# Local attention layers: stacked score operands and a new order of each engine's round

**Trace summary.** How to read it: one execution, slowest core, us unless ns; L and a number is a source line. 1 busy time by engine, 2 the same in 40 slices (tenths; PEclk the granted TensorE clock), 3 DMA queues, 4 the chain that set the end, 5 groups by cost and what they waited for, 6 DMA issues and landing times. The chain is left out here.

```text
span 6481.6 us, 108848 instructions
## 1 busy us (share of the span) xinstructions
PE 6166.7 (95%) x41920; PEld 3444.3 (53%) x42112; DVE 5091.6 (79%) x10817; ACT 3803.7 (59%) x6226; POOL 1699.0 (26%) x1259
## 2 busy tenths in 40 slices
PE   6999999999999999999999799999899899999899
PEld 2333333333333333333233688888788688888788
DVE  5877888877888878888886788888666788888666
ACT  1666665666656666656666566666333566666332
POOL 3011000001000100000000577777100577777111
PEclk7999999999999999999999899999999899999999
DMA  2001101111001110010000100000100100000111
GB/s 84 21 29 34 33 16 40 31 29 36 21 30 31 34 32 26 21 37 21 16 16 19 39 15 13 15 14 10 28 11 4 34 15 14 13 15 9 54 50 43
DMA packets 161677, 170.60 MB, mean 26 GB/s; under 512 B 26844, under 2 KB 146436, under 8 KB 161156
## 3 DMA queue, kind: packets, MB, share of 16 engines
q1 hardware_dynamic: 161156, 163.62, 8.9%
HBM read 104.04 MB, written 41.94 MB: 23 GB/s over the span
## 5 line engine op out<-in xcount | busy, mean ns | idle before, releaser
L533 ACT ACTIVATE a_pr<-a_w 128x1024 f32<-128x1024 f32 x2048 | 2078.4, 1024 | 1145.4 <-PE a_w L421 825.8
L637 DVE TENSOR_REDUCE a_mx<-a_b 128x1 f32<-128x512 f32 x2688 | 1740.2, 685 | 326.5 <-PE a_b L405 307.4
L405 PE MATMUL a_b<-a_kp,a_qp 96*128 96x512 bf16 x4096 | 1445.2, 387 | 111.7 <-DVE a_mx L637 48.6
L421 PE MATMUL a_w<-a_qp,a_kp 99*128 99x512 bf16 x4096 | 1225.3, 380 | 33.7 <-ACT a_pr L533 33.6
L635 DVE CUSTOM_DVE_ANT_0 a_junk<-a_b,a_gw 128x512 bf16<-128x512 f32 x1408 | 965.7, 686 | 246.6 <-PE a_b L405 206.9
L452 PE MATMUL a_po<-a_pr,a_v 128*17 128x512 f32 x8192 | 1067.8, 594 | 0.5 <-ACT a_pr L533 0.5
L405 PEld LDWEIGHTS a_b<-a_kp,a_qp 96*128 96x128 bf16 x4096 | 335.3, 97 | 1255.5 <-issue 701.1
L1378 POOL TENSOR_TENSOR l_p<-l_p,l_rc 128x512 f32<-128x512 f32 (+1 forms) x512 | 632.5, 1254 | 450.8 <-DVE l_rc L1291 450.8
L1185 ACT ACTIVATE l_p<-l_S,l_nm 128x256 f32<-128x256 f32 (+1 forms) x1024 | 467.8, 466 | 457.8 <-DVE l_nm L1283 457.6
L421 PEld LDWEIGHTS a_w<-a_qp,a_kp 99*128 99x128 bf16 x4096 | 388.3, 98 | 521.3 <-ACT a_pr L533 110.8
L1034 PE MATMUL l_G<-l_wqkv,l_hT 128*128 128x512 f32 x2304 | 606.9, 408 | 22.0 <-DVE l_wqkv L1323 9.5
(11 more groups left out here) (163 smaller groups left out, 8222.0 us busy)
## 6 DMA issues: line engine op xcount, KB each, us to landing
a_qp<-q_parts SPq DMA_DIRECT2D x384, 64.0 KB, 2.3
a_kp<-k_parts SPq DMA_DIRECT2D x384, 64.0 KB, 2.2
a_xc<-in_x SPq DMA_DIRECT2D x32, 512.0 KB
l_tab<-in_rotary SPq DMA_DIRECT2D x128, 128.0 KB, 2.1
q_parts<-a_stage SPq DMA_DIRECT2D x32, 384.0 KB, 2.5
k_parts<-a_stage SPq DMA_DIRECT2D x32, 384.0 KB, 2.6
x<-a_xc SPq DMA_DIRECT2D x16, 512.0 KB, 2.9
f_xo<-x SPq DMA_DIRECT2D x16, 512.0 KB
```

Of the source, the lines that this page charges most:

```text
L405: eng.matmul(bk, qp[s][0:96, qb * 128:qb * 128 + 128], kp[s][0:96, c * 512:c * 512 + 512], start=True, stop=True).then_inc(full, 1)
L421: m = eng.matmul(wide[u][:, c * 512:c * 512 + 512], kp[s][0:99, kb * 128:kb * 128 + 128], qp[s][0:99, u * 1024 + c * 512:u * 1024 + c * 51 ...
L533: eng.activation(pr[(2 * n + u) % NP][:, :], wide[u][:, :], ACT.Exp, scale=0.25).then_inc(s_exp[u], 1)
L637: t = eng.tensor_reduce(mx[g % 2][:, qb, c:c + 1], banks[i], X, ALU.max)
```

**Old kernel.**

| what | before |
|---|---|
| median of 3 runs | 6487.56 us (6486.48 to 6488.9) |
| profiled execution, its own time | 6483.36 us |
| its span | 6481.6 us |
| TensorE busy | 6166.7 us (95%) |
| VectorE busy | 5091.6 us (79%) |
| ScalarE busy | 3803.7 us (59%) |
| GpSimd busy | 1699.0 us (26%) |
| moved by DMA | 170.60 MB, 26 GB/s |

**Reference program.**

```python
h = shift_token(x)                         # half of the channels, one token later
q, k, v = split(h @ wqkv)                  # 8 heads of 64
q, k = l2norm(q) * q_scale, l2norm(k) * k_scale
q, k = rotary_xpos(q, k)
sim = einsum('bhwid,bhwjd->bhwij', 8 * q, k)   # 128 queries x 256 keys in a window
attn = softmax(where(mask, -big, sim))
o = einsum('bhwij,bhwjd->bhwid', attn, v)
x = x + o @ wo
```

**Patch.** q and k are first split into high and low parts in one buffer each. SyncE then issues ten DMA transfers a tile (each 64 rows of 2 KB) that stack the parts on the 128 rows: `qs` holds the high part of a head's q over its low part, `kh` the high part of k twice, `kl` the low part of k over zeros. A pair's scores are then, after the mask, four products of 256 columns (two heads, `kh` and `kl`; both key windows in one product) instead of six. The keys' windows lie in three slots, so for some tiles the two halves of a score row are exchanged (`place`). The output projection puts the high and low halves of `wo` side by side: four products of 512 columns and four of 256 instead of twelve of 256, and VectorE adds two halves. All four copies of turned probabilities are ScalarE's. `hT` and `oT` have one buffer instead of two. Each engine's loop has a new order; GpSimd's normalisations move one round later.

```diff
-    hT = [[sb(f"hT{i}{k}", [128, 256], F32R) for k in range(2)] for i in range(2)]
+    hT = [sb(f"hT{k}", [128, 256], F32R) for k in range(2)]
...
+    qs = [sb(f"qs{i}", [128, 2, 4, 128], F32R) for i in range(2)]
+    kh, kl = (sb(n, [128, 2, 3, 4, 128], F32R) for n in ("kh", "kl"))
...
+            if pos(t, pair) > 2:
+                pe.wait_ge(s_exp, pos(t, pair) - 2)
...
-            for k in ([0, 1] if w else [1]):
-                for x, y in PASSES:
-                    m = eng.matmul(z[:, :, k, :], qT[t % 2][x][:, pair * 128:pair * 128 + 128], kT[(t - 1 + k) % 3][y][:, pair, :, :],
+            pe.wait_ge(s_qs[t % 2], 64 * (t // 2 + 1))
+            pe.wait_ge(s_ks[t % 3], 96 * (t // 3 + 1))
+            slots = [t % 3] if not w else [0, 2] if t % 3 == 0 else [t % 3 - 1, t % 3]
+            step = slots[-1] - slots[0] or 1
+            for x in (kh, kl):
+                for h in range(2):
+                    m = eng.matmul(z[:, h, 0:2, :] if w else z[:, h, 1, :], qs[t % 2][:, h, pair, :],
+                                   x[:, h, slots[0]:slots[-1] + 1:step, pair, :] if w else x[:, h, slots[0], pair, :],
...
-            for x, z in PASSES:
-                for c in range(4):
-                    m = eng.matmul(G[1][:, 0:D], oT[t % 2][x][:, c * 128:c * 128 + 128], wo[z][:, c, :], start=i == 0, stop=i == 11)
+            for c in range(4):
+                eng.matmul(G[1][:, :], oT[0][:, c * 128:c * 128 + 128], wo[:, c, :, :].rearrange("p z n -> p (z n)"),
...
+            for c in range(4):
+                m = eng.matmul(G[1][:, 0:D], oT[1][:, c * 128:c * 128 + 128], wo[:, c, 0, :], start=False, stop=True, skip_group_check=True)
...
# TensorE's round
+            for i in range(3):
+                on(qkv, n, i)
+            on(qk_T, n - 1, 0)
+            on(sim, n - 2, 0)
+            on(p_T, n - 3, 0)
+            on(p_T, n - 3, 1)
+            on(qk_T, n - 1, 1)
+            on(sim, n - 2, 1)
+            on(out, n - 4)
+            on(sim, n - 2, 2)
+            on(p_T, n - 3, 2)
+            on(p_T, n - 3, 3)
+            on(x_T, n + 1)
+            on(sim, n - 2, 3)
+            for pair in range(4):
+                on(pv, n - 3, pair)
...
# ScalarE's round
+            on(qkv, n, 0)
+            on(qkv, n, 1)
+            on(squares, n)
+            on(qkv, n, 2)
+            on(qk_hi, n - 1, 0)
+            on(p_T, n - 3, 0)
+            on(p_T, n - 3, 1)
+            on(qk_hi, n - 1, 1)
+            on(sim, n - 2, 0)
+            on(sim, n - 2, 1)
+            on(p_T, n - 3, 2)
+            on(p_T, n - 3, 3)
+            on(sim, n - 2, 2)
+            on(x_hi, n + 1)
+            on(sim, n - 2, 3)
+            on(o_hi, n - 3)
...
# VectorE's round
+            on(recip, n - 3, 3)
+            on(scale, n - 1)
+            on(o_lo, n - 4)
+            on(rotate, n)
+            on(rotate_half, n, 0)
+            on(qk_lo, n - 1, 0)
+            on(sim, n - 2, 0)
+            on(rotate_half, n, 1)
+            on(qk_lo, n - 1, 1)
+            on(sim, n - 2, 1)
+            on(lengths, n)
+            on(recip, n - 2, 0)
+            on(sim, n - 2, 2)
+            on(out, n - 4)
+            on(recip, n - 2, 1)
+            on(x_lo, n + 1)
+            on(sim, n - 2, 3)
+            on(recip, n - 2, 2)
...
# GpSimd's round
+            for pair in range(4):
+                on(normalise, n - 3, pair)
+            on(scale_table, n + 1)
+            on(lengths, n)
...
# SyncE
+        def stack(t, n):
+
+            sp.wait_ge(s_kl if n else s_ql, t + 1)
+            if t > 1:
+                sp.wait_ge(s_sim, 4 * (t - 2) + 4)
+            for h in range(2):
+                rows = slice(64 * h, 64 * h + 64)
+                if n:
+                    s = t % 3
+                    for r in range(2):
+                        eng.dma_start(kh[64 * r:64 * r + 64, h, s, :, :].bitcast(F32), kT[0][rows, :, :].bitcast(F32)).then_inc(s_ks[s], 16)
+                    eng.dma_start(kl[0:64, h, s, :, :].bitcast(F32), kT[1][rows, :, :].bitcast(F32)).then_inc(s_ks[s], 16)
+                else:
+                    for r in range(2):
+                        eng.dma_start(qs[t % 2][64 * r:64 * r + 64, h, :, :].bitcast(F32), qT[r][rows, :, :].bitcast(F32)).then_inc(s_qs[t % 2], 16)
```

More of the change, by code:

```diff
@@ L940, in causal @@
     return np.concatenate([m, m], 1).astype(np.float32)
-SIM_PAIRS, NORM_PAIRS = (1, 0, 2, 3), (0, 2, 1, 3)
 SHIFT = 16 * 3
@@ L959, in local_layer @@
     wq = [sb(f"wqkv{i}", [128, 2, 3 * HL * DL], F32R) for i in range(2)]
-    wo = [sb(f"wo{i}", [128, 4, D], F32R) for i in range(2)]
+    wo = sb("wo", [128, 4, 2, D], F32R)
     tab = [sb(f"tab{i}", [128, 2, 2, DL]) for i in range(3)]
@@ L963, in local_layer @@
     ident, identb = sb("ident", [128, 128]), sb("identb", [128, 128], BF16)
-    mask = sb("mask", [128, 512], BF16)
+    mask = [sb(f"mask{i}", [128, 2, 2, 128], BF16) for i in range(2)]
     nh = sb("nh", [128, 16])
     sh = [sb(f"sh{i}", [128, 4, 128]) for i in range(2)]
-    hT = [[sb(f"hT{i}{k}", [128, 256], F32R) for k in range(2)] for i in range(2)]
+    hT = [sb(f"hT{k}", [128, 256], F32R) for k in range(2)]
     qk = sb("qk", [128, 2, HL, DL])
@@ L972, in local_layer @@
     ss, ri = [sb(f"ss{i}", [128, 16]) for i in range(2)], [sb(f"ri{i}", [128, 16]) for i in range(2)]
-    qT = [[sb(f"qT{i}{k}", [128, 512], F32R) for k in range(2)] for i in range(2)]
-    kT = [[sb(f"kT{i}{k}", [128, 4, 2, 128], F32R) for k in range(2)] for i in range(3)]
+    qT, kT = [sb(f"qT{k}", [128, 4, 128], F32R) for k in range(2)], [sb(f"kT{k}", [128, 4, 128], F32R) for k in range(2)]
+    qs = [sb(f"qs{i}", [128, 2, 4, 128], F32R) for i in range(2)]
+    kh, kl = (sb(n, [128, 2, 3, 4, 128], F32R) for n in ("kh", "kl"))
     v = [sb(f"v{i}", [128, HL * DL]) for i in range(5)]
@@ L978, in local_layer @@
     pT = [sb(f"pT{i}", [128, 2, 2, 128]) for i in range(4)]
-    oT = [[sb(f"oT{i}{k}", [128, 512], F32R) for k in range(2)] for i in range(2)]
+    oT = [sb(f"oT{k}", [128, 512], F32R) for k in range(2)]
     G = [ph.ps(f"G{i}", [128, 512]) for i in range(2)]
@@ L986, in local_layer @@
     mask32, wraw = sq[:, 0, :, :].rearrange("p h d -> p (h d)"), t1[1][:, :, :, :].rearrange("p a h d -> p (a h d)")
-    wo_flat = [x[:, :, :].rearrange("p a n -> p (a n)") for x in wo]
+    wraw_c = wraw.rearrange("p (c n) -> p c n", n=D)
     s_ident, s_cq, s_cw = ph.sem("ident"), ph.sems("cq", 2), ph.sem("cw")
@@ L995, in local_layer, with place, pos @@
     s_qh, s_ql, s_kh, s_kl = (ph.sem(n) for n in ("q_hi", "q_lo", "k_hi", "k_lo"))
-    s_max, s_exp, s_rc, s_norm = (ph.sem(n) for n in ("max", "exp", "recip", "normed"))
-    s_pa, s_pd, s_oh, s_ol, s_res = (ph.sem(n) for n in ("pT_act", "pT_dve", "o_hi", "o_lo", "res"))
+    s_qs, s_ks = ph.sems("q_stacked", 2), ph.sems("k_stacked", 3)
+    s_max, s_exp, s_rc, s_norm, s_half = (ph.sem(n) for n in ("max", "exp", "recip", "normed", "out_half"))
+    s_pc, s_oh, s_ol, s_res = (ph.sem(n) for n in ("pT_copied", "o_hi", "o_lo", "res"))
     s_prod, s_sqr, s_ss, s_inv, s_rot, s_ready, s_table = (ph.sem(n) for n in ("products", "sq_summed", "ss", "inverse", "rotated", "ready", "table"))
     n_zero = sum(1 for g in range(NT // 4) if 4 * g % W == 0)
-    def pos(pairs, t, pair):
-        return 4 * t + pairs.index(pair) + 1
+    def place(t, k):
+        return 1 - k if t % W and t % 3 == 0 else k
+    def pos(t, pair):
+        return 4 * t + pair + 1
     def zero_rows(g):
@@ L1033, in qkv @@
                 for c in range(2):
-                    m = eng.matmul(G[n % 2][:, :], hT[t % 2][x][:, c * 128:c * 128 + 128], wq[z][:, c, n * 512:n * 512 + 512], start=i == 0, stop=i == 5)
+                    m = eng.matmul(G[n % 2][:, :], hT[x][:, c * 128:c * 128 + 128], wq[z][:, c, n * 512:n * 512 + 512], start=i == 0, stop=i == 5)
                     i += 1
@@ L1051, in sim @@
             pe.wait_ge(s_idb, 1)
+            pe.wait_ge(s_kT0, 1)
             pe.wait_ge(s_mask, 1)
[L1053 to L1059, removed]
-            for k in ([0, 1] if w else [1]):
-                for x, y in PASSES:
-                    m = eng.matmul(z[:, :, k, :], qT[t % 2][x][:, pair * 128:pair * 128 + 128], kT[(t - 1 + k) % 3][y][:, pair, :, :],
+            if pos(t, pair) > 2:
+                pe.wait_ge(s_exp, pos(t, pair) - 2)
+            eng.matmul(s[:, :], identb[:, :], mask[place(t, 0)][:, :, :, :].rearrange("p h k n -> p (h k n)"), start=True, stop=False, skip_group_check=True)
+            pe.wait_ge(s_qs[t % 2], 64 * (t // 2 + 1))
[6 more added lines that the diff above has]
+                                   x[:, h, slots[0]:slots[-1] + 1:step, pair, :] if w else x[:, h, slots[0], pair, :],
                                    start=False, stop=True, skip_group_check=True)
@@ L1067, in p_T @@
             r = R[pair % 2]
[L1068 to L1072, removed]
+            pe.wait_ge(s_norm, pos(t, pair))
+            if pos(t, pair) > 2:
+                pe.wait_ge(s_pc, pos(t, pair) - 2)
```

(142 more changed lines are left out.)

**Estimate beforehand.** TensorE's order of work was taken to bound the kernel at 15.15 us a round; savings of 0.85, 0.2 and 0.3 us gave 13.8, forecast as 14.0, so 1.15 us times 128 rounds, 147 us, gave 6340 us, between 6280 and 6430.

**Effect.** The edit saved 1.8% of the run time.

The changed kernel took 6369.70 us (median of 4 runs, 6368.45 to 6375.02), the kernel before 6487.45 us (6486.48 to 6488.90): a ratio of 0.982 (95% interval 0.9803 to 0.9837), 118 us less. The forecast was 6340 us, between 6280 and 6430.

What follows compares the result with a forecast made beforehand.

Steps and rivals of the forecast that it cites:

- Four products instead of six for a pair of scores: TensorE's scores: two fewer products of 256 columns save 0.21 us a pair, 0.85 us a round.
- The four groups of value products in one row: TensorE's value products: standing in one row drops some short gaps between groups, 0.3 us a round by estimate.
- The output projection: TensorE's output projection: same columns, eight weight loads instead of twelve, 0.2 us back of its 1.70 us.
- The other engines follow at about 13.8 us: VectorE and ScalarE: waits at exponential steps and single buffers bring their joint chain close to 13.8 us a round.
- the forecast 11.1: VectorE's round: two copies and one subtraction less, an addition more, from 12.7 us to about 11.1 us.
- The forecast's strongest way to a slower kernel: Scores held up by the VectorE-ScalarE chain or k's six transfers: 15.5 us a round, about 6532 us; chance of slower 0.06.

**Why the prediction was right, and which of its terms were off.**

**What made the kernel faster.** Before, TensorE's order of work set a local layer's round: 15.15 us, busy for 638 of 640 us, about 15.1 us a round. The change took work out of that order: TensorE is busy for 568 of 600 us, about 13.35 us a round, and a round fell to 14.11 us. 1.04 us over 128 rounds is 133 us; some long rounds and the rounds at the start of a sequence gain less, and 118 us were measured. Two parts are shown to carry it. With two products put back in each pair of scores the kernel took 6443.7 us, 74 us more; with the value products set apart again 6461.5 us, 92 us more. Each was put back alone, into a kernel that also lost time in a new place (below), so the two need not add up to the gain.

**Four products instead of six for a pair of scores.** Forecast 0.85 us a round. Put back alone, the two extra products cost 0.69 us in an ordinary round. With one product of VectorE moved as well, so that TensorE is busy for 99% with six, they cost 0.72 us: they take 0.92 us of TensorE's order, and a last wait of TensorE was filled first. The mechanism was right; the term was a little too large for what reaches the end.

**The four groups of value products in one row.** Forecast 0.3 us a round by estimate. The groups alone give 0.46 us (four times 0.59 us against 1.90 us). Setting them apart cost 0.82 us in an ordinary round, since the work next to them grows too and two further waits of TensorE come up; the gaps and the place were not set apart. This was the most undersized term.

**The output projection.** Forecast 0.2 us for fewer weight loads; it went from about 1.62 to 1.50 us, from its first weight load to the next group's. With the value groups around it again, as before the change, the new form took 1.60 us, so nearly all of that gain belongs to its neighbours, and the projection's own part was about 0.02 us. The old form was not put back alone.

**The other engines follow at about 13.8 us, through a chain of VectorE and ScalarE in the exponentials and the single buffers.** This step failed. A joint chain did end close to that, but another one. Without new work GpSimd went from 463.68 of 640 us to 511.39 of 600, that is from 11.0 to 12.0 us a round, and VectorE's busy time fell to 11.9 us a round, not to the forecast 11.1. GpSimd's normalisations now run beside VectorE's products of two tensors, and they hold each other back: half of the rotation took 1.53 us instead of 0.68, which is the 0.8 us by which VectorE missed its forecast. TensorE's turning of k waited 0.59 us behind it. Moving that one product two places later in VectorE's order, with all work kept, gave 6309.9 us, 60 us less, and a round of 13.59 us. Leaving out most of the fourth normalisation gave 6297.9 us and the same round; leaving out most of the next GpSimd instruction gave 6365.9 us, no more than the runs can tell. So the loop through GpSimd and VectorE gave back 0.5 us a round of what TensorE was spared.

In the changed kernel VectorE's products of two tensors in SBUF (the memory that all engines share) took 1.53 and up to 4.45 us beside GpSimd's work, while a subtraction that reads one of its inputs from PSUM (where TensorE's results lie) kept its 0.68 us beside a running GpSimd instruction. The Trainium skill, "SBUF — State Buffer", section "SBUF: two separate sides", states that VectorE and GpSimd share one pair of ports under an exclusive lock, and that a VectorE instruction with two inputs in SBUF contends for it with a GpSimd instruction that reads SBUF. The trace agrees, as far as these durations show it.

**The total.** Forecast 14.0 us a round and 6340 us; measured 14.11 us and 6369.7 us, inside the range. That the round came so close is partly luck: TensorE's order was forecast at 13.8 us and can do with 13.59 us or less, as the kernel with the one product moved shows, and the loop, which the forecast did not have, took 0.5 us back. Of the 30 us between forecast and measurement, the 0.11 us a round make 14 us. Six rounds in which the scaling of VectorE was held for about 4.4 us add about 1.75 us each, 10 us in all. The forecast also counted 128 ordinary rounds; at the start of a sequence four rounds (read in the first layer) fell only from 59.0 to 55.8 us, about 1 us less than four ordinary ones gain, and there are three such places in each layer. The first rounds of a layer and what lies outside the rounds were not set apart.

**The transfers.** The forecast's strongest way to a slower kernel, scores held up by the chain of VectorE and ScalarE or by k's six transfers, did not come: the transfers landed in a median 2.4 us, some 3 us before the scores that read them, and TensorE waited for none.

**What to carry to other kernels.**

When work is taken from the engine that sets the pace, list what the other engines' instructions will now run beside; an engine whose work is unchanged can become slower and close a loop. A held instruction can be cheap to move: what counts is what stands behind it in its queue. Groups of small products of one shape were worth keeping in a row here, and such a gain should be sized with their neighbours and with the waits that the row covers.

**What the runs showed of the hardware.**

A VectorE product of two SBUF tensors beside GpSimd instructions was not slowed evenly but held until GpSimd let go: 0.68 us became 1.53 us, ending about 0.6 us after the normalisations did, which is nearly the length of a product that only then began. VectorE need not get in between two GpSimd instructions: one scaling of at best 1.22 us took 4.45 us while GpSimd ran its normalisations and the table one after another. In all six rounds of that kind a fill of 0.20 us had shifted GpSimd. GpSimd is held as well: its four normalisations took 6.00 us in ordinary rounds of the changed kernel and 4.03 us in those six.
